# Attention prepared by quarters and pairs of heads, TensorE's loop written out, no filler matmuls inside the loop

**Profiler page.** The page is one execution under the profiler, slowest core; times in us unless marked ns, Lnnn a source line. Parts: engine busy times, 40 slices in busy tenths (PEclk is TensorE's granted clock), DMA queues, the critical chain, the costliest instruction groups (busy, mean ns, idle before and its releaser), DMA issues.

```text
span 122.0 us, 1902 instructions; the slowest of 8 cores (120.7 to 122.0 us)
## 1 busy us (share of the span) xinstructions
PE 102.4 (84%) x677; PEld 47.0 (39%) x677; DVE 78.0 (64%) x194; ACT 76.0 (62%) x163; POOL 36.9 (30%) x69
## 2 busy tenths in 40 slices
PE   6879899739589849998997899898997996898890
PEld 2247466419434314333221222222421462664650
DVE  0671883874759997785989998881520275168642
ACT  4056455621985776788987888888874802635460
POOL 8960789530594400000000000000000025139880
PEclk9999999996776995599999999999999999999997
DMA  3830000000000000000000000000000000000002
GB/s 95 177 98 0 0 5 0 3 0 0 0 3 0 0 0 5 0 0 0 0 5 0 0 0 0 0 5 0 0 0 0 0 0 3 5 3 0 0 0 86
DMA packets 1017, 1.50 MB, mean 12 GB/s; under 512 B 112, under 2 KB 752, under 8 KB 1008
## 3 DMA queue, kind: packets, MB, share of 16 engines
q1 hardware_dynamic: 720, 0.88, 2.9%
q10 hardware_dynamic: 288, 0.51, 1.7%
HBM read 1.13 MB, written 0.26 MB: 11 GB/s over the span
## 4 chain that ended last, share of the span: by engine, by line
PE 58%; DVE 16%; ACT 12%; DMA 4%; POOL 4%; issue 3%; SPq 0%; DVEq 0%; ACTq 0%; POOLq 0%
PE ps L920 13%; PE ps L908 10%; ACT probs L686 6%; DVE nmax L503 6%; PE ps L880 5%; DMA smalls<-small 4%; PE ps L715 4%; PE ps L738 4%; PE ps L862 3%; PE ps L751 3%; PE ps L745 3%; PE ps L934 2%; PE ps L731 2%; ACT tok L561 2%; PE ps L720 2%
## 5 line engine op out<-in xcount | busy, mean ns | idle before, releaser
L503 DVE TENSOR_REDUCE nmax<-ps 128x2 f32<-128x1024 f32 x32 | 37.7, 1218 | 6.1 <-PE ps L880 5.9
L686 ACT ACTIVATE probs<-ps 128x512 f32<-128x512 f32 x64 | 34.8, 606 | 7.1 <-PE ps L908 6.9
L278 POOL TENSOR_TENSOR rstd<-var,minus_half 128x2 f32<-128x2 f32 x6 | 4.2, 708 | 61.1 <-DVE var L363 61.1
L908 PE MATMUL ps<-qmst,kst 64*128 64x512 bf16 x64 | 20.4, 404 | 2.6 <-ACT probs L686 0.9
L715 PE MATMUL ps<-warm 128*128 128x128 bf16 (+1 forms) x109 | 20.9, 303 | 1.1 <-POOL warm L273 1.1
L880 PE MATMUL ps<-kst,qst 64*128 64x512 bf16 x64 | 17.3, 424 | 1.9 <-DVE nmax L503 1.8
L920 PE MATMUL ps<-probs,vst 128*32 128x512 f32 x128 | 17.2, 608 | 1.3 <-ACT probs L686 1.3
L908 PEld LDWEIGHTS ps<-qmst,kst 64*128 64x128 bf16 x64 | 4.9, 94 | 22.9 <-ACT probs L686 16.1
L715 PEld LDWEIGHTS ps<-warm 128*128 128x128 bf16 x109 | 9.4, 109 | 9.6 <-issue 5.9
L561 ACT ACTIVATE xT<-ps 128x256 f32<-128x256 f32 x6 | 2.3, 383 | 10.8 <-PE ps L720 10.6
L527 DVE RECIPROCAL rden<-ps 128x8 f32<-128x8 f32 x8 | 1.6, 201 | 10.7 <-PE ps L934 10.7
(11 more groups left out here) (98 smaller groups left out, 156.7 us busy)
## 6 DMA issues: line engine op xcount, KB each, us to landing
smalls<-small ACTq DMA_DIRECT2D x1, 369.0 KB, 5.7
larges<-large SPq DMA_DIRECT2D x1, 280.0 KB, 2.7
out<-x SPq DMA_DIRECT2D x2, 128.0 KB, 1.7
smalls<-small SPq DMA_DIRECT2D x1, 196.0 KB, 5.3
x<-x ACTq DMA_DIRECT2D x1, 128.0 KB, 2.8
x<-x SPq DMA_DIRECT2D x1, 128.0 KB, 2.6
```

Of the source, the lines that this page charges most:

```text
L503: nc.vector.tensor_reduce(nmax[:, p, lt], ps[:, bank:bank + 2, :], AX_X, ALU.max, negate=True).then_inc(s("s_used"), 1)
L686: nc.scalar.activation(probs[:, of % SLOTS, S * mt:S * mt + S], ps[:, bank, :], ACT.Exp, scale=SCALE)\
L908: last = nc.tensor.matmul(ps[:, bank, :], kst[rows, pair, P * mt:P * mt + P], qmst[rows, pair, :], start=True, stop=True)
```

**Timings so far.**

| what | value |
|---|---|
| median time | 124.5 us (124.24 to 124.6) |
| profiled execution, its time / its span on the slowest core | 123.77 / 122.0 us |
| PE, DVE, ACT, POOL busy | 84%, 64%, 62%, 30% of the span |
| chain that ended last | PE 58%, DVE 16%, ACT 12% |

**Computes.**

```python
x = x + 0.5 * ffn(layernorm(x))      # three cycles of a four-layer coupling net, and a twist
x = x + attn(layernorm(x))           # 16 heads of 8 dimensions, with rotary embedding
x = x + 0.5 * ffn(layernorm(x))
...
q, k = rope(q), rope(k)
attn = softmax(einsum('blhd,bmhd->bhlm', q, k) * 8 ** -0.5)
out = einsum('bhlm,bmhd->blhd', attn, v) @ w_out.T
```

**Modification.** The preparation is cut into four quarters of 4 heads, q and k side by side in one instruction. VectorE rotates and splits only quarter 0 (with two of ScalarE's copies); GpSimd does quarters 1 to 3 alone, copies to bf16 included, and splits the row maxima of pairs 3 to 6. Turned pairs (q and k in one bank) are copied whole, by ScalarE out of the ring or, for pair 7, by VectorE in a turn of its own. The exps of both heads of a pair follow each other throughout. TensorE's order of steps, items and products is a written list, and the filler matmul behind each of the first 6 score steps is gone; fillers ahead of the projections, ahead of the first turn and at the start of the second feed-forward are added. The last group's products are split in two column halves in two banks.

```diff
-LEAD = 3
-SCORES_TIME = 46, 25
-MAX_AT = (4, 13)
-
-
-WARM = (9, 2, 1), 4, (2, 3, 2, 11), 1, 1
+SIDE = QUARTER * QUARTERS * T * HC
+BLOCK = 2 * T * 2 * DH
+
+WARM = (9, 2, 1), 9, (2, 3, 2, 11), 6
+START_WARM = 5, 6
 CYCLE_WARM = 3, 4, 3, 2, 3, 4
-PV_LAG = 2
-PV_AT = 1
-PV_TAKE = 2
-
-SUMS_AT = [(H - 3, 2), (H - 2, 0), (H - 2, 3)]
-FILL_AT = (3, 7, 11, 15)
 RING = 3
-
-
-def scores_behind(n):
-
-    span, count = SCORES_TIME
-    return [j + 2 * LEAD for j in range(2 * (H - LEAD)) if j * span // count == n]
+LAST = PAIRS - 1
+POOL_SPLITS = range(3, LAST)
+DVE_TURNS = {4: 7}
+PV_TAKEN = {34: 0, 55: 1, 67: 2}
...
+    exps = [(2 * p + par, mt) for p in range(PAIRS) for mt in range(T) for par in range(2)]
+    turns = {0: [('pair', 1), ('pair', 2), ('pair', 3), ('max', 0)], 6: [('pair', 4), ('max', 1)], 11: [('pair', 5)], 15: [('max', 2)], 22: [('max', 3)], 30: [('max', 4)], 33: [('pair', 6)], 39: [('max', 5)], 46: [('max', 6)], 54: [('max', 7)]}
...
+            def split_quarter(quarter):
+
+                rotate(nc.gpsimd, pool, quarter, qk[:, quarter - 1])
+                for e in range(2):
+                    last = nc.gpsimd.tensor_copy(one_side(quarter, e, 2 * e, 1, 3),
+                                                 dims(rope[:, quarter])[:, e].unsqueeze(2).to_broadcast([P, BLOCK // DH, 3, DH]))
+                last.then_inc(of_quarter("part0", quarter), 1)
+                subtract_first(nc.gpsimd, pool, quarter)
+                for e, slot, step in ((0, 3, 2), (1, 1, 4)):
+                    last = nc.gpsimd.tensor_copy(one_side(quarter, e, slot, step, 2),
+                                                 dims(rest[:, quarter])[:, e].unsqueeze(2).to_broadcast([P, BLOCK // DH, 2, DH]))
+                last.then_inc(of_quarter("part1", quarter), 1)
+                subtract_second(nc.gpsimd, pool, quarter)
+
             pool.wait_ge(s("large_in"), 16)
-            pool.wait_ge(s("qk1_done"), 1)
-            for e in (1, 0):
-                rotate(nc.gpsimd, pool, 1, e, qk_columns(qk1[:], e))
-            for e in (1, 0):
-                subtract_first(nc.gpsimd, pool, 1, e)
-            for e in (1, 0):
-                subtract_second(nc.gpsimd, pool, 1, e)
+            pool.wait_ge(s("qk_kept1"), 1)
+            pool.wait_ge(s("first_part2"), 1)
+            split_quarter(1)
+            pool.wait_ge(s("qk_kept2"), 1)
+            for quarter in (2, 3):
+                split_quarter(quarter)
+
+            for p in POOL_SPLITS:
+                pool.wait_ge(s("s_used"), last_step(p) + 1)
+                nc.gpsimd.tensor_copy(side_max(p)[:, :, :, MAX_COL], nmax[:, p]).then_inc(s("pool_m_hi"), 1)
+                pool.wait_ge(s("pool_m_hi"), p - POOL_SPLITS[0] + 1)
+                nc.gpsimd.tensor_tensor(side_max(p)[:, :, :, MAX_COL + 1], nmax[:, p], side_max(p)[:, :, :, MAX_COL], ALU.subtract)\
+                    .then_inc(s("pool_m_parts"), 1)
...
+            rotate(nc.vector, dve, 0, ps[:, QK_BANKS[0], :].rearrange("p (e n) -> p e n", e=2)[:, :, 0:BLOCK])
+            nc.vector.tensor_copy(part_slots(0, 0, 2), dims(rope[:, 0])).then_inc(s("first_part0"), 1)
+            subtract_first(nc.vector, dve, 0)
+            nc.vector.tensor_copy(part_slots(0, 5, 5), dims(rest[:, 0])).then_inc(s("first_part1"), 1)
+            subtract_second(nc.vector, dve, 0)
+
+            dve.wait_ge(s("q_turned"), 1)
+            nc.vector.tensor_copy(qkst[:, 0, 0], turned(TURN_Q)[:, 0]).then_inc(s("q_filled"), 1)
+
+            def row_max(i):
+                kind, p, lt = STEP_LIST[i]
+                dve.wait_ge(s("s_ready"), i + 1)
+                bank = SCORE_BANK + 2 * (i % 2)
+                if kind == "turn":
+                    nc.vector.tensor_copy(qkst[:, p], turned(bank)).then_inc(s("s_used"), 1)
+                else:
+                    nc.vector.tensor_reduce(nmax[:, p, lt], ps[:, bank:bank + 2, :], AX_X, ALU.max,
+                                            negate=True).then_inc(s("s_used"), 1)
...
+            act.wait_ge(s("first_part0"), 1)
+            for e in range(2):
+                last = copy(one_side(0, e, 2 * e + 1, 1, 2),
+                            one_side(0, e, 2 * e, 1, 1).to_broadcast([P, BLOCK // DH, 2, DH]))
...
+            act.wait_ge(s("first_part1"), 1)
+            copy(part_slots(0, 3, 1), part_slots(0, 5, 5)).then_inc(s("copied_parts"), 1)
+            act.wait_ge(s("first_rope_mul"), 1)
+            copy(qk[:, 0], halves(ps[:, QK_BANKS[0], :])[:, :, BLOCK:2 * BLOCK]).then_inc(s("qk_kept1"), 1)
+            act.wait_ge(s("k_turned"), 1)
+            copy(qkst[:, 0, 1], turned(TURN_K)[:, 0]).then_inc(s("k_filled"), 1)
...
+                    keep_warm(START_WARM[0], P)
                     layer1(n, 0)
                     transpose_x(2 * n, 1)
+                    keep_warm(START_WARM[1], P)
...
+            def turn_pair(p, bank):
+
+                pe.wait_ge(of_quarter("part2", p // 2), nth(p // 2))
+                turn(0, p, turned(bank)[:, 0])
+                return turn(1, p, turned(bank)[:, 1])
...
+                if i >= 2:
+                    pe.wait_ge(s("s_used"), i - 1)
+                if kind == "turn":
+                    last = turn_pair(p, SCORE_BANK + 2 * (i % 2))
...
+                halves = ((PV_BANK, slice(0, HS)), (LATE_PV_BANK, slice(HS, S))) if g == GROUPS - 1 else ((PV_BANK, slice(0, S)),)
...
+            keep_warm(WARM[3], bank=SCORE_BANK)
             pe.wait_ge(s("ident_ready"), 1)
-            for e in (1, 0):
-                for one in turn(0, e, [turned(bank)[:, 0] for bank in TURN_BANKS[e]]):
-                    one.then_inc(s(("q_turned", "k_turned")[e]), 1)
-            keep_warm(WARM[3], bank=SCORE_BANK)
-
-            for h in range(LEAD):
-                for step in (2 * h, 2 * h + 1):
-                    scores(*divmod(step, T))
-
-                    keep_warm(WARM[4], bank=RING_BANKS[2])
-                if h < 2:
-                    into_ring(h)
-            into_ring(2)
-
-            for n in range(RING, len(ring)):
-                into_ring(n)
-                if ring[n] not in exp_at:
-                    continue
-                u, i = divmod(exp_at[ring[n]], T)
-                for step in scores_behind(exp_at[ring[n]]):
-                    scores(*divmod(step, T))
-                if i == PV_AT and u >= PV_LAG:
-                    products((u - PV_LAG) // T, (u - PV_LAG) % T)
-                if (u, i) in SUMS_AT:
-                    for a in range(2):
-                        sums(SUMS_AT.index((u, i)), a)
-                if (u, i) == (H - 1, 2):
-                    products(GROUPS - 1, 2)
-            products(GROUPS - 1, T - 1)
+            pe.wait_ge(s("tok_ready"), 2)
+            pe.wait_ge(s("first_part2"), 1)
+            pe.wait_ge(s("copied_parts"), 2)
+            turn(1, 0, turned(TURN_K)[:, 0]).then_inc(s("k_turned"), 1)
+            turn(0, 0, turned(TURN_Q)[:, 0]).then_inc(s("q_turned"), 1)
...
-            for h in range(LEAD):
-                for step in (2 * h, 2 * h + 1):
-                    scores(*divmod(step, T))
-
-                    keep_warm(WARM[4], bank=RING_BANKS[2])
-                if h < 2:
-                    into_ring(h)
...
+            steps(2); items(1); steps(1); steps(1); items(1); steps(1); items(1)
+            steps(1); items(1); items(3); steps(1); items(1); steps(1); items(3); steps(2)
+            items(3); steps(1); items(3); steps(1); items(1); steps(1); items(2)
+            products(0, 0); steps(1); items(3); products(0, 1); items(1); steps(2); items(3); products(0, 2)
+            items(1); steps(1); items(2); steps(1); items(3); steps(1); items(1); products(0, 3); steps(1)
+            items(3); steps(1); items(1); steps(1); items(4); steps(2); items(2); products(1, 0); items(1)
+            steps(1); items(2); products(1, 1); items(2); steps(2); items(2); products(1, 2); items(1)
+            steps(1); items(1); steps(1); items(2); products(1, 3); steps(1); items(3); products(2, 0)
+            items(1); steps(2); items(2); products(2, 1); items(1); steps(1); items(2); products(2, 2)
+            items(3); products(2, 3); items(3); sums(0, 0); sums(0, 1); items(2); sums(1, 0); sums(1, 1)
+            items(2); products(3, 0); items(2); products(3, 1); items(2); sums(2, 0); products(3, 2)
+            products(3, 3); sums(2, 1)
```

More of the change, by code:

```diff
@@ L74, in ring_order @@
-def ring_order():
[L81 to L95, removed]
@@ L98, in slots, with dve_steps @@
-def slots(parts, part):
-    at = [i for i, v in enumerate(parts) if v == part]
-    return slice(at[0], at[-1] + 1, at[1] - at[0] if len(at) > 1 else 1)
+RING = 3
+LAST = PAIRS - 1
+POOL_SPLITS = range(3, LAST)
+DVE_TURNS = {4: 7}
+PV_TAKEN = {34: 0, 55: 1, 67: 2}
+def dve_steps():
+    steps = []
+    for p in range(PAIRS):
+        steps += [("max", p, lt) for lt in range(T)]
+        if p in DVE_TURNS:
+            steps.append(("turn", DVE_TURNS[p], None))
+    return steps
+STEP_LIST = dve_steps()
```

(112 more changed lines are left out.)

217 lines of the change are left out of this document (97 added, 120 removed).

**Effect.** Change in run time: -5.7%.

The changed kernel takes **117.29 us** (median of 8, 117.02 to 117.52); measured beside it, the kernel before took 124.24 to 124.6. The ratio is 0.9429 with a 95% interval of 0.9413 to 0.9445: 5.7% faster, about 7.2 us. The two traces hold 6.3 us of it: the profiled executions took 123.77 and 117.52 us, and the one of before was 0.7 us quicker than its median.

What follows compares the result with a forecast made beforehand. The loop was taken to be bound by the order in which TensorE serves ScalarE and VectorE, with a late start. Sum: 124.5 - 1.1 (start) - 3 (loop) - 0.3 (behind it) + 0.4 (filler) = 120.5 us, range 117.8 to 123.8.

Steps and rivals of the forecast that it cites:

- the loop's term: Between first and last exp: better order, whole-pair copies and VectorE's share in one give back about 3 us of 50.2.
- The clock in that term: TensorE's granted clock in the loop: no change on balance, since fillers leave the loop and others are added ahead.
- The start: Ahead of the loop: first row maximum about 34.3 us instead of 36.28, first exp about 42.5, a gain of 1.1.
- Fillers: Leaving the loop and added ahead of it: no clock change on balance; one extra ahead of the projections costs about 0.4 us.
- Behind the loop: After the last exp: split last products and added fillers, which lie in waits, gain about 0.3 us.
- The risk named for the other side: GpSimd's quarter takes 10 us, clock stays low into the loop: first exp 46, total 126.5 us; chance of slower 0.10.

**Why the prediction was wrong.**

The forecast was 120.5 us and the time 117.29. The direction and the reason were right: a start that comes earlier, and a TensorE order that lets the exps run closer together. The step that failed is the loop's term: a better order was to give back 3 us between the first exp and the last, and it gave back 6.0 on the slowest cores.

**The main cause of the measured outcome is the written order in which TensorE serves ScalarE and VectorE.** With everything else of the change kept and the loop's order of before put back (with it, pair 7's copy on ScalarE), the kernel took 123.6 us instead of 117.3, and the loop from first to last exp 49.6 us instead of 43.6. With the written order alone, put into the kernel before, it took 120.1 to 121.4 us and the loop 44.3 instead of 48.4.

**The loop's term: 3 us forecast, 6.0 measured.** The step took ScalarE's 6.9 us of waits for the scores that TensorE computes a second time, which the trace of before shows, and gave back less than half. Inside the loop, on the slowest cores, the waits ahead of the exps fell from 5.6 to 2.1 us, the waits ahead of the copies of q and k from 1.7 to 0.2, and one new wait of 0.5 us ahead of a turned maximum came. ScalarE was also busy for 1.1 us less, since one wide copy moved to VectorE; on ScalarE it holds the exps up by 0.9 us. Together that is 5.6 of the 6.0 us; the rest lies in gaps too short to be listed. The waits ahead of the copies stood in the same view of the trace before and weren't counted, and halving the rest was caution without a row behind it.

**The clock in that term.** The forecast said that fewer fillers in the loop and more ahead of it would change nothing on balance. In the kernel before, the granted clock of the slowest core was 0.50 from 45.5 to 52.3 us, and its first 16 exps took 15.6 us, against 14.0 on the four cores that kept a clock of 1.00 from 40 to 50 us. In the changed kernel the lower clock reaches from 37.6 to 47.9 us on the slowest core and these exps took 12.0 us, against 11.4 with the fillers put back and the clock at 1.00. So the slowest core paid about 1.5 us to the clock in the loop before and about 0.6 after, and the loop shortened by 6.0 us there but by 4.8 on the median core. The gain of the order itself, between cores at a clock of 1.00 and with all copies left on ScalarE, is 4.4 us (48.1 to 43.7).

**The start: first row maximum 2 us sooner forecast, first exp 1.1.** On the slowest cores it was 2.4 and 0.5; on the median cores 3.1 and 1.5. The reason held: pairs 2 and 3 stand in the ring ahead of the first maxima and wait for GpSimd, whose quarter took 5.7 us where 6.2 were forecast. TensorE stood 1.50 us for it. During that wait its clock fell to 1.2 GHz on the slowest core (0.50 granted from 37.6 to 47.9 us), where exp 0 came at 43.1; on the core that kept it at 1.00 until 43.4 us, exp 0 came at 41.5.

**Fillers.** That their absence in the loop changes nothing in the time held: with six of them back the kernel took 117.3 us. The 0.4 us put down for one more filler ahead of the projections didn't come. In the kernel before, the clock was at its lower level from 28.4 to 31.8 us, and the 24 projection matmuls took 4.76 us; in the changed kernel it was 1.00 and they took 2.03 and 1.06. The extra fillers stood in waits, and the first rotation began at 29.09 us, before at 29.11.

**Behind the loop: 0.3 us of gain forecast, 0.2 lost** (from the last exp's start to the residual sum 5.0 us before, 5.2 after), since two products stand behind the last exp now. That is part of the trade that made the last 16 exps 1.9 us shorter: with the old places of the last products and sums they took 12.3 us instead of 9.6, the end behind them was 0.45 us shorter, and the kernel took 119.7 us.

**The sum.** Forecast: 1.1 + 3 + 0.3 - 0.4 = 4.0 us. The traces of the slowest cores: 0.5 + 6.0 - 0.2 = 6.3 us. The loop is 3.0 us more than forecast, the start and the end are 1.1 less, and the filler's 0.4 didn't come. That the misses on start and end took some of the loop's miss away is luck. The rest of the 7.2 us between the medians isn't in the traces: the profiled execution of before took 123.77 us, 0.7 less than its median.

**Not additive.** New preparation with the old order: under 1 us of gain. Written order with the old preparation: about 4. Both: 7.2. The median cores show where the earlier start went. With the old order exp 0 came 1.0 us sooner than before and the loop was 1.2 us longer, all of it among the first 16 exps (15.5 us against 14.3); from 45 to 50 us these ran at a granted clock of 0.50, before at 0.88. In the kernel before, the cores at 0.55 and 0.52 took as long (15.6 and 15.5 us), so the lower clock accounts for that loss. Why the clock falls there with one preparation and order more than with another, no run shows.

**Which part of the order** does it is partly open. Score steps spread evenly made the loop 2.6 us longer (46.2 against 43.6), or 1.9 on the cores whose clock stayed up. The places of the last products and sums are worth 2.8 us of the last 16 exps (12.3 against 9.6). Taking over one trait alone into the old order gave no shorter time: paired exps 128 us and more, two later copies 124.3, later products 124.7, against 123.6. Paired exps with products behind them at their new places, and nothing else, were not run.

The risk named for the other side was that GpSimd needs 10 us for its quarter; it took 5.7. The Trainium skill, in "Trainium Architecture — The Big Picture", section "The five engines, in one table", puts GpSimd at half of VectorE's rate for streaming elementwise work. The trace agrees roughly: 256 columns of f32 took 0.72 us on GpSimd and 0.42 on VectorE, in the rotation's first product as in its sum, which reads SBUF on both.

The same table of the Trainium skill says that ScalarE does simple arithmetic slower than VectorE, up to about three times per element. Here the copy of a whole pair took 1.02 us on ScalarE and 0.68 on VectorE, 1.5 times, which lies within that bound.

**What to carry to other kernels.**

Where one in-order engine feeds two others through small rings, the order of its instructions can be worth as much as any engine's speed: here about 4 us alone, and 6.3 us of 123.6 together with one copy moved to VectorE and the clock that came with it, with the same 726 matmuls on the feeding engine. Place a long instruction group (a product, 1.07 us) behind the items that keep the consumer busy meanwhile, and not right behind the item whose result it needs: where that was done here, TensorE stood for 0.69 to 1.29 us and ScalarE then for up to 1.48. Judge such an order as a whole: each of three traits of the good order, put alone into the old one, shortened no time here. In a forecast count every wait of the starved engine, those ahead of its copies too, and look at the granted clock core by core before two kernels are compared: between cores of the kernel before it was worth 1.5 us of the first 16 exps.

**What was not expected of the hardware.**

With more fillers ahead of the projections (nine in place of four, and one behind each of two transposes) the granted clock was 1.00 from 25 to 35 us, on every core and in every kernel here that has them; in the two kernels without them it was 0.66 to 0.83. No run changed these fillers alone. The next fall came later instead: on the slowest core from 37.6 to 47.9 us.

How deep and when the clock fell differed between cores of one execution of one program. From 40 to 45 us it was 0.50 on the slowest core and 0.84 on core 0, with the first exp 1.7 us apart. From 35 to 40 us TensorE was as little busy on both (2.64 and 2.69 us of 5), and the clock was 0.76 on one and 1.00 on the other; what decides between them isn't shown.
